# A graph kernel's preparation stage rebuilt: loads from the inputs, index columns laid out turned, radial net with its units on partitions

### What is the reference?

```python
h = jnp.maximum(_layernorm(x), 0.0)
# layer 0
src = h[edge_src]; s0 = src[:, :64]; s1 = src[:, 64:].reshape(-1, 64, 3)
out0 = alpha * (einsum('ei,io->eo', s0 * a0, w_00_0) + inv_sqrt3 * einsum('eim,em,io->eo', s1, a1, w_11_0))
out1 = alpha * (einsum('ei,io,em->eom', s0, w_01_1, a1) + einsum('eim,io->eom', s1 * a0[:, :, None], w_10_1))
hid = silu(edge_len_emb @ fc_w1 / sqrt(10)) * SILU_NORM        # 25,000 x 10 @ 10 x 64
msg_rad = hid @ fc_w2 / sqrt(64)                               # 25,000 x 64 @ 64 x 1
x = x + segment_sum(concat([out0, out1]) * msg_rad, edge_dst) / 4
# layer 1
h = jnp.maximum(_layernorm(x), 0.0)
Wh = einsum('nf,hfd->hnd', h, W)
attn = softmax over the edges of each target of leaky_relu(s1[src] + s2[dst])
x = x + segment_sum(attn * Wh[src], dst)
```

### What was edited?

The edge lists are no longer copied to work tables; `order_edges` loads them straight into SBUF, on SyncE's queue, while ScalarE's queue loads the weights, and waits for all of them. The host hands in the source column, three shifts of the target column, the spare rows and the highest target of each group in the layout in which they are used, so that four index columns are made without a turn and four are still turned. The radial net puts its 2 x 64 units on partitions: 14 chunks of two 448-column matmuls, one Silu over 896 columns and seven matmuls of two columns that do the sum over the units, straight into PSUM. Mask stores go from SyncE's queue to ScalarE's.

```diff
-STEPS = 8
+PARTS = 8
+STEPS = PARTS + 4
 RECORD = 2 + 4 + LEN_IN
-RT = HALF // NG
+CT = 7
+CHUNKS = HALF // CT
+CW = CT * P // 2
...
+        def load_edges(sp, dst, dst_cols, src_cols, attr, lens, landed):
+            for k in range(3):
+                sp.dma_start(sh.raw[:, k], dst[k:k + EPAD].rearrange("(h q p) -> q h p", h=2, p=P)).then_inc(landed if k == 2 else seen_in, 16)
+            sp.dma_start(sh.dst_cols[:], dst_cols).then_inc(landed, 16)
+            sp.dma_start(sh.index[SRC][:], src_cols).then_inc(landed, 16)
+            for h in range(2):
+                sp.dma_start(sh.lens[h * LEN_IN:(h + 1) * LEN_IN], lens[:, h * HALF * P:(h + 1) * HALF * P]).then_inc(landed, 16)
+            sp.dma_start(sh.attr[:], attr).then_inc(landed, 16)
         @block.sync
         def _(sp):
-            for k in range(2):
-                sp.dma_start(seen[:, k], io.dst[k:k + EPAD].rearrange("(h q p) -> q h p", h=2, p=P)).then_inc(seen_in, 16)
+            load_edges(sp, io.dst, io.dst_cols, io.src_cols, io.attr, io.lens, edges_in)
+            sp.dma_start(sh.highest[:], io.dst_highest).then_inc(edges_in, 16)
+            sp.wait_ge(edges_in, 112)
...
             with sp.Else():
-                sp.dma_start(io.src_w, io.src).then_inc(working, 16)
...
-                sp.wait_ge(working, 64)
+                sp.sem_inc(ticks)
+        @block.scalar
+        def _(act):
+            act.dma_start(sh.spare[:], io.spare_rows).then_inc(weights_in, 16)
+            act.wait_ge(fc1_cleared, 2)
+            for h in range(2):
+                act.dma_start(sh.fc1[h * LEN_IN:(h + 1) * LEN_IN, h * HIDDEN:(h + 1) * HIDDEN], io.fc_w1).then_inc(weights_in, 16)
+                act.dma_start(sh.fc2[h * HIDDEN:(h + 1) * HIDDEN, h:h + 1], io.fc_w2).then_inc(weights_in, 16)
+            act.dma_start(sh.w_a[:], io.w_a).then_inc(weights_in, 16)
+            act.dma_start(sh.w_b[:], io.w_b).then_inc(weights_in, 16)
+            act.dma_start(sh.w_c[:, :, 0:FEAT], io.w_c.rearrange("(c p) n -> p c n", p=P)).then_inc(weights_in, 16)
+            act.dma_start(sh.a_all[:], io.a.partition_broadcast(P)).then_inc(weights_in, 16)
+            act.wait_ge(weights_in, 144)
...
+            pool.memset(sh.fc1[:], 0.0).then_inc(fc1_cleared, 1)
+            pool.memset(sh.fc2[:], 0.0).then_inc(fc1_cleared, 1)
...
+            chain(dve.tensor_copy(seen_f[:], sh.raw[:, 0:2]))
...
+        factors = ps[:, 7, 0:TILES].rearrange("p (t h) -> p t h", h=2)
...
-            for k, shift in enumerate((None, 0, 1, 2)):
...
-            sp.dma_start(attr[:], io.attr_w).then_inc(weights_in, 16)
+            sp.wait_ge(made, 4)
             sp.dma_start(io.nodes[PAD_NODE:DUMMY], zeros[0:1]).then_inc(spare_rows_out, 16)
             sp.dma_start(io.nodes[DUMMY:OUT_ROWS].rearrange("(a p) c -> p a c", p=P),
                          zeros[:].unsqueeze(1).broadcast_to([P, DUMMY_TILES, FEAT])).then_inc(spare_rows_out, 16)
             copy_nodes(sp, io, sh, 0, EARLY_ROUNDS)
-            sp.wait_ge(masks_made, 2)
-            sp.dma_start(io.first_mask.rearrange("(h q p) -> q h p", h=2, p=P), first_mask[:]).then_inc(masks_out, 16)
-            sp.dma_start(io.last_mask.rearrange("(h q p) -> q h p", h=2, p=P), last_mask[:]).then_inc(masks_out, 16)
             sp.wait_ge(spare_rows_out, 32)
-            sp.wait_ge(masks_out, 32)
...
-            def group(g, slot, n):
...
-            for_groups(pool, 4, group)
...
-            dve.wait_ge(edges_in, 96)
-            dve.tensor_copy(cols[:, SRC], raw[:, 0]).then_inc(dve_step, 1)
-            dve.tensor_copy(prv[:], raw[:, 1]).then_inc(dve_step, 1)
-            dve.tensor_copy(own[:], raw[:, 2]).then_inc(dve_step, 1)
             steps[0] += 3
-            chain(dve.tensor_copy(nxt[:], raw[:, 3]))
...
-            chain(dve.tensor_tensor(is_last[:], own[:], nxt[:], ALU.not_equal))
+            dve.wait_ge(dve_step, 3)
+            dve.tensor_tensor(is_last[:], flat[:, 1], flat[:, 2], ALU.not_equal).then_inc(dve_step, 1)
+            steps[0] += 1
+            chain(dve.tensor_tensor(is_first[:], flat[:, 1], flat[:, 0], ALU.not_equal))
             dve.tensor_scalar(first_mask[:], is_first[:], -BIG, None, ALU.mult).then_inc(masks_made, 1)
             dve.tensor_scalar(last_mask[:], is_last[:], -BIG, None, ALU.mult).then_inc(masks_made, 1)
-
...
-            chain(dve.tensor_tensor(cols[:, FIRST_ROW], work[:], dummy[:], ALU.add))
...
+            dve.tensor_copy(col[:], sh.dst_cols[:]).then_inc(dve_step, 1)
+            steps[0] += 1
+            chain(dve.tensor_copy(spare[:], sh.spare[:]))
+            dve.tensor_tensor(border[:, 0], col[:, 1], col[:, 0], ALU.not_equal).then_inc(dve_step, 1)
+            steps[0] += 1
+            chain(dve.tensor_tensor(border[:, 1], col[:, 1], col[:, 2], ALU.not_equal))
+            dve.tensor_scalar(sh.index[DST][:], col[:, 1], float(NODES - 1), None, ALU.min).then_inc(dve_step, 1)
+            steps[0] += 1
+            chain(dve.tensor_tensor(col[:, 1], col[:, 1], spare[:], ALU.subtract))
+            chain(dve.tensor_tensor(border[:], border[:], col[:, 1:2].broadcast_to([P, 2, TILES]), ALU.mult))
+            for k, out in ((0, FIRST_ROW), (1, LAST_ROW)):
+                dve.tensor_tensor(sh.index[out][:], border[:, k], spare[:], ALU.add)
...
-            def group(g, slot, n):
...
-            for half in range(4):
+            for half in range(2):
                 dve.wait_ge(cols_turned, half + 1)
                 for k in (2 * half, 2 * half + 1):
                     at = k % 2 * TILES
-                    dve.tensor_copy(sh.index[k][:], ps[:, half, at:at + TILES])
-
-            dve.wait_ge(factor_in, NG)
+                    dve.tensor_copy(sh.index[END + k][:], ps[:, half, at:at + TILES])
+            dve.wait_ge(radial_done, CHUNKS)
             halves = lambda ap: ap.rearrange("p (h t) c -> p h t c", h=2)
-            dve.tensor_tensor(halves(sh.coef[:]), halves(attr[:]),
-                              factors[:].rearrange("p t h -> p h t").unsqueeze(3).broadcast_to([P, 2, HALF, 4]), ALU.mult)
+            dve.tensor_tensor(halves(sh.coef[:]), halves(sh.attr[:]),
+                              factors.rearrange("p t h -> p h t").unsqueeze(3).broadcast_to([P, 2, HALF, 4]), ALU.mult)
         @block.tensor
         def _(pe):
-            pe.wait_ge(weights_in, 112)
...
-                                     lens_slot[:, slot % 2, t * P:(t + 1) * P], fc1[:], start=True, stop=True)
+            def project_lens(c):
+                wait_past(pe, hidden_done, c - 1)
+                for k in range(2):
+                    at = c * CT * P + k * CW
+                    last = pe.matmul(ps[:, 2 + c % 2 * 2 + k, 0:CW], sh.fc1[:], sh.lens[:, at:at + CW], start=True, stop=True)
                 last.then_inc(hidden_in, 1)
-            for_groups(pe, 4, group)
-            pe.wait_ge(made, 6)
+            def sum_hidden(c):
+                pe.wait_ge(hidden_done, c + 1)
+                for t in range(CT):
+                    last = pe.matmul(factors[:, c * CT + t], hidden[:, c % 2, t * P:(t + 1) * P], sh.fc2[:], start=True, stop=True)
+                last.then_inc(radial_done, 1)
+            project_lens(0)
+            project_lens(1)
+            for c in range(CHUNKS):
+                sum_hidden(c)
+                if c + 2 < CHUNKS:
+                    project_lens(c + 2)
+            pe.wait_ge(made, 5)
             pe.wait_ge(cols_made, 1)
-            for k in range(8):
+            for k in range(4):
...
-            def copy_lens(g, slot):
...
-            for_groups(act, 4, group)
+            act.wait_ge(masks_made, 2)
+            act.dma_start(io.first_mask.rearrange("(h q p) -> q h p", h=2, p=P), first_mask[:]).then_inc(masks_out, 16)
+            act.dma_start(io.last_mask.rearrange("(h q p) -> q h p", h=2, p=P), last_mask[:]).then_inc(masks_out, 16)
+            for c in range(CHUNKS):
+                act.wait_ge(hidden_in, c + 1)
+                wait_past(act, radial_done, c - 1)
+                act.activation(hidden[:, c % 2].rearrange("p (k e) -> p k e", k=2), ps[:, 2 + c % 2 * 2:4 + c % 2 * 2, 0:CW], ACT.Silu,
+                               scale=RADIAL_SCALE).then_inc(hidden_done, 1)
+            act.wait_ge(masks_out, 32)
...
+            order_edges(nc, io, sh)
+            prepare(nc, io, sh)
...
+        "src_cols": columns(src_padded),
+        "dst_cols": np.stack([columns(dst_padded[k:k + EPAD]) for k in range(3)], axis=1),
+        "dst_highest": dst_padded[1:1 + EPAD].reshape(NG, GE)[:, GE - 1].reshape(1, NG),
```

More of the change, by code:

```diff
@@ L50 @@
 EARLY_ROUNDS = 8
-assert TILES % G == 0 and HALF % NG == 0 and COPY_ROWS % COPY_RUN == 0 and COPY_ROUNDS * ROUND_ROWS == NODES
+assert TILES % G == 0 and HALF % CT == 0 and COPY_ROWS % COPY_RUN == 0 and COPY_ROUNDS * ROUND_ROWS == NODES
 W_SCALE = float(1.0 / np.sqrt(2.0 * MUL) * 1.679177 / np.sqrt(64.0) / np.sqrt(16.0))
@@ L134, with order_edges @@
     pass
-def order_edges(nc, io):
-    PARTS = 4
+def order_edges(nc, io, sh):
```

(172 more changed lines are left out.)

20 lines of the change are left out of this document (removed).

### What did one profiled run look like?

One profiled execution on the slowest core, in us unless ns is written; L12 is line 12 of the kernel. 1 busy time (PEld: TensorE's weight loads), 2 busy tenths in 40 slices (PEclk: granted clock), 3 DMA queues, 4 the chain that ended last, 5 costly groups with the idle time before them and its releaser, 6 DMA issues. The chain is left out here.

```text
span 1878.7 us, 30284 instructions
## 1 busy us (share of the span) xinstructions
PE 1473.5 (78%) x7270; PEld 1244.9 (66%) x7270; DVE 1078.2 (57%) x3349; ACT 729.7 (39%) x2014; POOL 1420.4 (76%) x1338
## 2 busy tenths in 40 slices
PE   1938697788777788728888785898979889899794
PEld 1837687777776677625565564787767767777672
DVE  4445575555555555327777774666665665665662
ACT  1524354334334333314555553434333333333331
POOL 1657788888888888866666663588888888888887
PEclk9999798878888878859999998556565555555656
DMA  7999944444444444535555555355556556555555
GB/s 195 296 305 328 310 72 73 73 75 75 73 75 73 73 75 73 68 82 169 162 163 165 166 164 169 95 101 120 114 112 121 112 114 119 112 116 120 110 97 59
DMA packets 148702, 243.05 MB, mean 129 GB/s; under 512 B 21616, under 2 KB 125939, under 8 KB 146608
## 3 DMA queue, kind: packets, MB, share of 16 engines
q0 software_dynamic: 84672, 128.51, 37.8%
q1 hardware_dynamic: 63988, 114.06, 19.0%
HBM read 161.51 MB, written 133.78 MB: 157 GB/s over the span
## 5 line engine op out<-in xcount | busy, mean ns | idle before, releaser
L565 DVE BATCH_NORM_STATS2 layer_parts<-layer_rows 128x6 f32<-128x256 f32 x392 | 137.5, 413 | 476.7 <-DMA layer_rows<-x,layer_src_slot 258.5
L673 POOL DMA_INDIRECT nodes<-layer_msg,layer_dst_slot x196 | 329.1, 1679 | 47.1 <-issue 33.0
L1063 POOL DMA_INDIRECT nodes<-layer_result,layer_out_slot x196 | 318.0, 1622 | 47.7 <-issue 31.7
L754 PEld LDWEIGHTS psum<-layer_sel,layer_prod 128*128 128x128 f32 x1568 | 238.1, 221 | 107.5 <-issue 59.9
L754 PE MATMUL psum<-layer_sel,layer_prod 128*128 128x128 f32 x1568 | 246.9, 309 | 78.4 <-DVE layer_prod L737 78.3
L556 POOL DMA_INDIRECT layer_rows<-nodes,layer_dst_slot x196 | 244.7, 1249 | 73.2 <-issue 58.1
L556 POOL DMA_INDIRECT layer_rows<-x,layer_src_slot x196 | 221.7, 1131 | 82.3 <-issue 60.3
L556 POOL DMA_INDIRECT project_rows<-nodes,project_src_slot x196 | 198.8, 1014 | 86.8 <-issue 63.1
L923 PE MATMUL psum<-w_c_sb,project_turned 128*128 128x264 f32 x784 | 216.8, 400 | 52.5 <-ACT project_turned L956 38.2
L1188 PEld LDWEIGHTS psum<-w_dst_sb,layer_turned 128*128 128x128 f32 x784 | 199.3, 312 | 39.5 <-issue 3.7
L1200 PE MATMUL psum<-layer_weighted,layer_sel 128*128 128x264 f32 x392 | 224.8, 673 | 0.0
(11 more groups left out here) (141 smaller groups left out, 2369.2 us busy)
## 6 DMA issues: line engine op xcount, KB each, us to landing
nodes<-x SPq DMA_DIRECT2D x125, 400.0 KB
wh_rows<-project_wh SPq DMA_DIRECT2D x49, 528.0 KB
layer_wh<-wh_rows SPq DMA_DIRECT2D x49, 528.0 KB
layer_rows<-x,layer_src_slot POOLq DMA_INDIRECT x196
nodes<-layer_msg,layer_dst_slot POOLq DMA_INDIRECT x196
project_rows<-nodes,project_src_slot POOLq DMA_INDIRECT x196
layer_rows<-nodes,layer_dst_slot POOLq DMA_INDIRECT x196
nodes<-layer_result,layer_out_slot POOLq DMA_INDIRECT x196
```

Of the source, the lines that this page charges most:

```text
L565: last = dve.bn_stats(ln.parts[:, slot, u], ln.rows[:, slot, u])
L673: pool.indirect_dma_start(io.nodes, bass.IndirectOffsetOnAxis(ap=dst_slot[:, slot, u:u + 1], axis=0), msg[:, slot, u], None, bounds_check= ...
L754: last = pe.matmul(acc[u % 2][:, c * P:(c + 1) * P], prod[:, q, u, c * P:(c + 1) * P], sel[:, q, 0, u], start=(c == 0), stop=True, skip_gr ...
L1063: pool.indirect_dma_start(io.nodes, bass.IndirectOffsetOnAxis(ap=out_slot[:, slot, u:u + 1], axis=0), result[:, slot, u], None, bounds_che ...
```

### How fast was the old version?

| what | value |
|---|---|
| time, median of 3 runs | 1846.32 us (1834.97 to 1846.94) |
| span of the profiled execution (the page gives it no other time) | 1878.7 us |
| PE busy | 1473.5 us (78%) |
| POOL busy | 1420.4 us (76%) |
| DVE busy | 1078.2 us (57%) |
| ACT busy | 729.7 us (39%) |
| DMA moved | 243.05 MB |

### What did the forecast say?

The prediction took copies and radial net ahead of layer 0's barrier as the bound, 45 to 53 us after the loads; the first gather near 76 instead of 96.83 us gave 1846 - 21 = 1825 us, range 1808 to 1842.

### Did it help?

Slower: a run takes 1.2% more time than it did.

The kernel with the change took 1864.2 us (median of 4, 1860.71 to 1868.82), the kernel before 1840.7 us beside it (median of 4, 1834.97 to 1846.94): a ratio of 1.0125, 95% interval 1.0083 to 1.0166. It is 23.5 us slower. The profiled execution after took 1860.71 us, with a span of 1859.0 us.

A forecast was written before the change was run, and what follows sets the result against it.

The forecast's parts named there:

- That is 43 us, little less than before: New radial net on TensorE before layer 0: 28 wide matmuls 20 us plus 98 narrow ones 23 us, 43 us.
- The comparison with the old net: Radial net before layer 0: old one kept TensorE 51.0 us, new one 43 us, so work moved, not saved.
- GpSimd and VectorE drop out of the loop: Radial net loop before layer 0: these two engines no longer take part, while ScalarE keeps up; no separate size.
- The copies as a floor: SyncE's copies ahead of the barrier: 40 x 0.4 MB and 2 MB of zeros take 53 us at 338 GB/s, unshortened.
- The start of the new loads' users: Start of the kernel: about 2.7 MB of loads on two queues last until 21 us; copies then run to about 74.
- The stages behind the barrier: From layer 0 on: same code, so the change is worth only what it brings the barrier forward.
- nearly all kept: Behind the first gather: of 21 us gained there, nearly all stays, as later groups wait on gathers and engines.
- The forecast way to slower: Preparation and last stage: loads crawl at 84 GB/s for 32 us, lower clock adds 1%, 1865 us; chance 0.04.

### Why was the prediction wrong?

**The main cause of the outcome.** The new radial net keeps TensorE busy for 89 us ahead of the first barrier, from 24.9 to 114 us, where the old one had TensorE from 36.4 to 90.1 (first trace of the kernel before). That moved the first gather of layer 0 from 98.2 (a second trace of the kernel before) to 119.1 us, by 20.9 us. The kernel became 23.5 us slower by the medians (1864.2 against 1840.7 us), 18.2 us against the larger sample of the kernel before (1846.05, eleven runs), and 17.0 us between the two traced runs, where 3.9 us came back behind the gather. Three runs show that it is the net: with the old net put back into the changed kernel it took 1833.3 us instead of 1864.2; with the new net alone in the old kernel 1875.4 instead of 1846.05; and with only the sum over units made cheap, by bf16 operands, 1833.8 instead of 1864.2.

**The step that failed** was "That is 43 us, little less than before", the price of the new net on TensorE; it took 89 us. It counted 28 wide and 98 narrow matmuls and gave each the time of one trace instruction, 0.72 and 0.24 us. But the traces have two instructions for every f32 matmul: the old net's row carried a count of 196 for the 98 matmuls of its code (49 steps of two), and the changed kernel has 56 and 196 for 28 and 98. The size per instruction was about right: the weight loads of the wide ones start 0.745 us apart, and 14 narrow ones take 3.15 us, 0.225 each. For the wide ones that was in part luck: the 412 ns behind the 0.72 is a mean of overlapping instructions, whose row has 3.3 us of busy time for ten, 0.33 each. Two instructions each make 28 x 2 x 0.745 = 41.7 us and 98 x 2 x 0.225 = 44.1 us, together 86 us. That was to be seen beforehand, by setting the count of the old net's row beside its loops.

**The comparison with the old net failed with it.** The old net streams as many columns through its first layer (98 x 128 = 12,544, as 28 x 448) and needed 51.0 us of TensorE for it. It did the second layer beside that, on GpSimd and VectorE:

```profile
L392 POOL TENSOR_TENSOR prepare_radial<-prepare_hidden,prepare_fc 128x256 f32<-128x256 f32 x49 | 35.7, 729 | 39.4 <-ACT prepare_hidden L517 32.6 <-DVE prepare_factors L472 4.0 <-issue 1.8
...
L472 DVE TENSOR_REDUCE prepare_factors<-prepare_radial 128x256 f32 (+1 forms) x49 | 20.6, 420 | 30.7 <-POOL prepare_radial L392 30.7
```

The new net does the second layer in turn with the first on the engine that was already the fullest in that stage. "GpSimd and VectorE drop out of the loop" was true, and was no gain: what they had done in parallel became 44 us in series.

**The copies as a floor** held in their price: 53 us were forecast from the end of the loads. SyncE began the node copies at 27.1 and stood at the barrier from 83.0 us (the barrier opened at about 117.5, and it had waited 34.5), so they took 56. Their earlier start did not come. The forecast had them from 21 to 74 us, but in the kernel before SyncE had begun to issue them at 23.49 already, while loads were still running:

```profile
23.49 63.01 SPq L122 DMA_DIRECT2D nodes<-x  x40
```

They ended there at 86.5 us, so the change brought their end forward by 3.5 us (5.0 against the second trace, 88.0) and not by 13. With the net behind them they no longer ended the stage. With the sums in bf16 they did, and the first gather came at 81.9 us, where 76 was forecast for a preparation bound by copies.

**The start of the new loads' users** was forecast at 21 us. SyncE, which issued the last load at 4.7 us, waited 17.0 us for the loads, until about 22; TensorE began at 24.9 behind the barrier of the first block, and the copies, which also wait for the zeros that GpSimd makes, at 26.3. That cost 4 to 5 us of the gain. For TensorE the earlier start was real against the old 36.4 us, but with the old net put back it brought only 0.6 us ahead of the gather: VectorE had other work in its queue until 44 us before it took its first sum.

**The stages behind the barrier** were forecast to keep their length. In the changed kernel they did within 5.4 us each. But "nearly all kept", the forecast for a gain ahead of the barrier, did not hold where there was such a gain: with bf16 sums the first gather came 16.3 us before that of the kernel before, and layer 0 then took 12.6 us longer, 727.2 instead of 714.6. Why was not tested by a run of its own; GpSimd's waits for the node copies there grew from 3.9 to 15.9 us.

**The forecast way to slower** gave 1865 us, next to the measured 1864.2, by luck: it took crawling loads that end at 32 us, late copies and a lower granted clock in the last stage. The loads did move at 84 GB/s from 10 to 20 us, but were in at about 22; the copies did not end the stage; and the last stage's granted clock was 0.56 before and 0.57 after.

### What carries over to other kernels?

Before a row is used as the price of an operation, set its count beside the loops of the code, and divide its busy time by the count of the loops for a first price: the old net's 51.0 us by 98 matmuls are 0.52 us each. Its mean of 440 ns is no such price, since neighbouring instructions overlap (196 x 440 ns would be 86 us). Moving a reduction to TensorE pays only if it is cheap there or TensorE has room in that stage; here 98 matmuls with two moving columns cost 43.9 us in f32, as long as their weight loads (42.8 us), with two loads for each. An earlier load is worth only as much as the queue of the last engine in the loop allows.

### What did the runs show of the hardware that was not expected?

Seven narrow matmuls (128 x 128 weights, two moving columns) took 3.15 us with f32 operands and 0.34 us with bf16, a factor of nine, at the full granted clock in both. In f32 each is two instructions in the trace (196 for 98 in the code), in bf16 one (98 for 98). The groups of the run with bf16 sums have the weight loads:

```profile
L463 PEld LDWEIGHTS psum<-prepare_fc_half,prepare_hidden 128*128 128x128 bf16 x98 | 3.7, 105 | 18.6 <-issue 17.8 <-ACT prepare_hidden L490 0.8
```

The mean of one is 105 ns there against 330 ns in f32, and there are half as many. The Trainium skill, in "FP8 and Floating Point Precision", section "TensorE Precision Notes", says that true FP32 takes four passes through the array. The factor of nine is more than that, and no run here shows how many passes these matmuls took. In "TensorE: Matmul & The Clock Gate", section "Weight-path perf modes — Fast Weight Load (FWL) and DoubleRow", it says that the faster weight load is on for 128 weights whose type is not FP32; the shorter load in bf16 agrees with that, though no run here shows that this is its reason.
